# Reordering ScalarE's copies in step 1 of a gated two-network FFN, and loading the gate's weights and x's rows some steps later

**Profile.** One profiled execution on the slowest core, in us unless ns is written; L12 is line 12 of the kernel. 1 busy time (PEld: TensorE's weight loads), 2 busy tenths in 40 slices (PEclk: granted clock), 3 DMA queues, 4 the chain that ended last, 5 costly groups with the idle time before them and its releaser, 6 DMA issues.

```text
span 2017.7 us, 34984 instructions
## 1 busy us (share of the span) xinstructions
PE 2000.8 (99%) x13846; PEld 1872.7 (93%) x13846; DVE 1632.2 (81%) x1914; ACT 1198.1 (59%) x1658; POOL 81.1 (4%) x56
## 2 busy tenths in 40 slices
PE   8999999999999999999999999999999999999997
PEld 7999999999999999999999999999999999999997
DVE  6778788887887878878788787887888878888776
ACT  5555566655665556665666656665566565656653
POOL 0001000010000100001000010000100001000000
PEclk9999999999999999999999999999999999999999
DMA  6334333443334333343333442424423343233431
GB/s 214 100 95 136 104 95 95 154 126 98 95 110 148 120 95 104 111 141 116 95 120 101 136 126 84 126 95 145 133 74 121 99 158 121 86 105 121 139 95 42
DMA packets 188021, 230.88 MB, mean 114 GB/s; under 512 B 13266, under 2 KB 152530, under 8 KB 185810
## 3 DMA queue, kind: packets, MB, share of 16 engines
q1 hardware_dynamic: 187858, 228.65, 35.6%
HBM read 220.21 MB, written 8.39 MB: 113 GB/s over the span
## 4 chain that ended last, share of the span: by engine, by line
PE 95%; DVE 2%; DMA 1%; issue 1%; ACT 0%; SPq 0%; POOL 0%; DVEq 0%; POOLq 0%; ACTq 0%
PE ps_pv L272 35%; PE ps_out L281 34%; PE ps_c L272 26%; DMA a_src<-shared 1%; DVE al L540 1%; DVE gate_prod L705 0%; ACT ah L382 0%; SPq L187 0%; DVE a_src L557 0%; DVE hidl L540 0%; DVE s_out L737 0%; DVE wo0l L540 0%; ACT hidh L413 0%; DVE s_out L764 0%; DVE a_src L553 0%
## 5 line engine op out<-in xcount | busy, mean ns | idle before, releaser
L540 DVE TENSOR_TENSOR al<-a_src,ah 128x512 fp32r<-128x512 f32 (+2 forms) x385 | 543.0, 1410 | 103.3 <-ACT ah L382 99.8
L272 PE MATMUL ps_pv<-xh,al 128*128 128x256 f32 x2048 | 580.8, 284 | 3.4 <-ACT ps_pv L480 3.2
L272 PE MATMUL ps_pv<-xh,ah 128*128 128x256 f32 x2048 | 580.3, 283 | 0.0
L272 PE MATMUL ps_pv<-xl,ah 128*128 128x256 f32 x2048 | 580.2, 283 | 0.0
L382 ACT CAST ah<-a_src 128x2048 fp32r<-128x2048 f32 x381 | 453.7, 1191 | 1.9 <-DVE a_src L557 1.9
L272 PE MATMUL ps_c<-xh,al 128*128 128x256 f32 x1540 | 436.3, 283 | 1.0 <-DVE xl L540 0.6
L272 PE MATMUL ps_c<-xh,ah 128*128 128x256 f32 x1540 | 436.4, 283 | 0.0
L272 PE MATMUL ps_c<-xl,ah 128*128 128x256 f32 x1540 | 436.4, 283 | 0.0
L272 PEld LDWEIGHTS ps_pv<-xh,al 128*128 128x128 f32 x2048 | 393.7, 192 | 4.4 <-issue 4.1
L272 PEld LDWEIGHTS ps_pv<-xl,ah 128*128 128x128 f32 x2048 | 393.9, 192 | 0.0
L272 PEld LDWEIGHTS ps_pv<-xh,ah 128*128 128x128 f32 x2048 | 393.8, 192 | 0.0
(11 more groups left out here) (74 smaller groups left out, 2420.4 us busy)
## 6 DMA issues: line engine op xcount, KB each, us to landing
a_src<-shared SPq DMA_DIRECT2D x256, 256.0 KB, 3.9
a_src<-experts SPq DMA_DIRECT2D x256, 256.0 KB, 3.9
raw_wo<-shared SPq DMA_DIRECT2D x128, 256.0 KB, 2.9
raw_wo<-experts SPq DMA_DIRECT2D x128, 256.0 KB, 2.8
x_src<-x_cols SPq DMA_DIRECT2D x32, 256.0 KB, 4.7
x_res<-x_rows SPq DMA_DIRECT2D x8, 1024.0 KB, 9.1
out<-s_out SPq DMA_DIRECT2D x7, 1024.0 KB, 6.4
g_sb<-g_rows SPq DMA_DIRECT2D x1, 2048.0 KB, 8.8
```

What stands on the lines that cost most here:

```text
L272: mm = nc.tensor.matmul(ps[:, a * HALF:(a + 1) * HALF], a_op[ap][:, i, a, k, :], x_op[xp][:, j, k, :], start=(start and a == 0 and k == 0 ...
L540: nc.vector.tensor_tensor(to, of, hi.bitcast(F32), ALU.subtract).then_inc(done, 1)
```

**Old kernel.**

| what | before |
|---|---|
| median of 3 runs | 2019.01 us (2018.78 to 2020.03) |
| the profiled execution, its span | 2019.46 us, 2017.7 us |
| busy PE / DVE / ACT | 2000.8 / 1632.2 / 1198.1 us (99 / 81 / 59%) |
| granted clock over the span | 0.997 |
| granted clock, 29.2 to 32.0 us and 32.0 to 36.0 us | 0.73 and 0.76 |
| P5's, P6's, P2's last matmul in step 1 starts | 23.22, 24.66, 26.10 us |
| P7's first matmul in step 1 starts | 29.39 us |
| second layer in step 1, then P4, then step 2's P1 start | 33.74, 39.34, 40.77 us |
| 24 matmuls of two products / of a second layer, at 50 to 62 us | 2.87 / 5.73 us |
| DMA share and rate, 36.0 to 37.5 us | 1.03, 382 GB/s |
| g0 (2048 KB), x's rows (1024 KB), from issue to landing at the start | 8.8, 12.5 us |

**Computes.**

```python
def _gated_ffn(x, wi0, wi1, wo):
    g = jax.nn.gelu(x @ wi0, approximate=True)
    l = x @ wi1
    return g * l @ wo
...
share_out = _gated_ffn(hidden_states, sWi0, sWi1, sWo)
wi0 = Wi0[type_label]; wi1 = Wi1[type_label]; wo = Wo[type_label]
hg = jax.nn.gelu(jnp.einsum('bsd,bdf->bsf', hidden_states, wi0), approximate=True)
hl = jnp.einsum('bsd,bdf->bsf', hidden_states, wi1)
expert_out = jnp.einsum('bsf,bfd->bsd', hg * hl, wo)
gate_in = jnp.concatenate([expert_out[:, 0], share_out[:, 0]], axis=-1)
weights = jax.nn.softmax(jax.nn.relu(gate_in @ g0) @ g1, axis=-1)
...
return x + (expert_out * w0 + share_out * w1)
```

**Modification.** Step 1 is `n == 1`. ScalarE's cast of the second group of weights now stands behind the copy of P5, and the casts for the second layer (`hid_hi`, `wo_hi`) behind the copy of V. SyncE issues the loads of the gate's weights (g0, g1) in its step 3 and that of x's first rows in its step 5, not in step 0.

```diff
-                    if first and c == 0:
+                    if first and c == 3:
                         sp.dma_start(g0_sb[:, :, :, :], g0_rows).then_inc(gate_weights_loaded, 16)
                         sp.dma_start(g1_sb[:, :, :], g1_rows).then_inc(gate_weights_loaded, 16)
+                    if first and c == 5:
                         sp.dma_start(x_res[:, :, :], x_rows[0]).then_inc(x_res_loaded, 16)
...
                     sc.wait_ge(x_sums_done, 4)
                     nc.scalar.copy(x_op[HI][:, P7, :, :], x_src[:, P7, :, :]).then_inc(x_hi_done, 1)
-                    a_hi(1, 1, 1)
-                hid_hi(n - 1)
-                if n == 1:
-                    wo_hi(0, 0)
+                else:
+                    hid_hi(n - 1)
                 sc.wait_ge(p_done[P5], n)
                 nc.scalar.copy(p5[:, :, :], halves(ps_p5)).then_inc(p5_saved, 1)
+                if n == 1:
+                    a_hi(1, 1, 1)
                 sc.wait_ge(p_done[P6], n)
                 sc.wait_ge(p5_saved, n)
                 nc.scalar.copy(ps_p5, ps_v).then_inc(v_copied, 1)
+                if n == 1:
+                    hid_hi(0)
+                    wo_hi(0, 0)
                 a_hi(n, s, 2)
```

**Outcome.** The edit hardly moved the run time (-0.19%).

| | before | after |
|---|---|---|
| median of 18 runs each, taken side by side | 2019.41 us (2018.17 to 2022.04) | 2015.92 us (2014.65 to 2016.92) |
| ratio to before, 95% interval | | 0.9981 [0.9974, 0.9989] |
| the profiled execution, its span | 2019.46 us, 2017.7 us | 2016.26 us, 2014.5 us |

The account below looks back on a forecast made before the run. TensorE was taken to set the end, with only its waits in the first 60 us to win. 3.0 + 0.6 = 3.6, less a little, gave 3.4 us and so 2015.6 us, between 2014.3 and 2017.8.

Parts of the forecast that it names:

- V's wait: Step 1: P5's copy at about 23.55 us, V's copy at 25.05, P7 starts at about 26.5 instead of 29.4.
- What takes V's place: Step 1: VectorE's chain 0.6 us later, TensorE waits 0.9 us for wo0l; step 2 starts at 37.8, not 40.8.
- The 1.5 us of low clock: Opening, up to step 2's start: some 1.5 us of low clock, counted beside 3.0 us of wait; 3.0 us won.
- The sum: Whole kernel: 3.0 + 0.6 = 3.6 us, less a little for copies that don't line up: 3.4 us won.
- the order's term: Steps 1 and 2: ScalarE's new order starts step 2's first product 3.0 us earlier.
- the term of the loads: Step 2: without the early loads TensorE's 0.5 us wait for hidl goes, 0.6 us with its restart.
- The way to the other side: Steps 4 to 6: moved loads hold up weights, stop TensorE, drop its clock: about 2024 us; chance of slower 0.04.

**Why the prediction hit the time, and what its sum hid.**

**The main cause.** TensorE lost its time in two places of the opening: 3.0 us for the copy of V in step 1, which ScalarE had queued behind the casts for the second layer, with a clock of 0.73 to 0.76 after it; and, close behind, the second layer of step 2, which needs hidl, the low part of the hidden layer. hidl stood in VectorE's program behind sums that waited for weights, and those stood behind 3 MB of other loads (the gate's weights and x's rows). ScalarE's new order moves the first limit, the later loads move the second, and neither is worth much alone: with ScalarE's order alone the kernel took 2021.05 us, with the later loads alone 2018.56, with both 2015.92, against 2019.2 to 2019.4 before.

**V's wait: right.** The prediction let P5's copy run at 23.55 us and P7 start at 26.5, then held by a weights' operand and not by V. Measured 23.62 and 26.46. V's copy ended at 25.64 and the operand's subtraction at 26.41. The operand holds P7 by little: its first matmul starts 0.28 us after the one before it, where 0.12 us is usual. (The prediction calls it the third group's operand; the row that it reads, 24.52, is the second group's, P7 and P3.)

**What takes V's place: right.** It said that VectorE's chain would come 0.6 us later, that TensorE would wait 0.9 us for wo0l, the low part of the second layer's weights, and that step 2 would start at 37.8 instead of 40.8. Measured 0.66, 0.76 and 37.79. The 1.5 us of low clock that it counted came back too: at step 1's second layer 3.38 us are won (33.74 to 30.36), of which 2.98 are left at step 2's start. With the cast of the second group of weights put back ahead of P5's copy, the rest as changed, step 2 starts 0.59 us earlier after step 1's copy of P1 (15.35 against 15.94 us), so it is indeed this chain that gives the start.

**The sum: right with both parts in, wrong as the worth of each.** The total, 3.4 to 3.6 us, came out (3.5 by the medians, 3.56 at step 2's second layer). It was put together as 3.0 us for ScalarE's order plus 0.6 us for the loads, the latter read off as the wait for hidl seen before. With both parts in place the path shows these terms: step 2 starts 2.98 us earlier, and the 0.52 us wait for hidl behind it is gone. But the prediction did not ask what holds TensorE if it comes to hidl 3 us sooner and the loads stay. That wait was 0.5 us only because TensorE came late to it. With ScalarE's new order alone TensorE does win step 1, then waits 2.05 us for hidl and goes through the second layer at a clock that falls to 0.81 and 0.76, and the kernel is no faster than before (2021.05 us, 1.8 us slower by the medians, ratio 1.0010 [1.0000, 1.0019]). So the order's term was worth nothing without the loads, and the term of the loads depends on the order: some 0.6 us by the medians with ScalarE's old order, within the noise, and 5.1 us with the new one (2021.05 to 2015.92). The total did not depend on this split, as both parts came at once.

**How the loads reached TensorE.** VectorE's order does it and not the traffic: with ScalarE's new order, the 3 MB left in front and hidl taken ahead of the sums in step 2, VectorE waited 2.69 us for the weights, TensorE not at all for hidl, and the kernel took 2016.70 us. With ScalarE's new order alone hidl's cast was over by 41.28 and hidl ran at 46.73, 5.45 us later, behind the sums. The Trainium skill, "TensorE: Matmul & The Clock Gate", section "Architectural detail: the array is 16× 32×32, not 1× 128×128", states that ScalarE and VectorE take their queues strictly in order; this trace agrees, with those 5.45 us. "DMA: Bandwidth & Descriptors" of the Trainium skill, section "Two DMAs through the same engine are not ordered", states that within one queue of one DMA engine descriptors start in order; the traces agree in so far as the weights issued from 31.87 us on, behind the 3 MB, were used at 46.95 only (the kernel before), and those issued from 31.11 on with nothing large in front were there when VectorE came for them at 40.86 (the kernel after).

**The way to the other side: did not happen.** It was that the moved loads hold up weights in steps 4 to 6. After the change VectorE waited for no load from 60 to 140 us, and the clock stayed at 1.00 through the 0.8 and 0.3 us waits that were left in steps 1 and 2.

**What to carry to other kernels.**

A wait seen in a profile is the part of a delay that the wait before it didn't cover: before one adds the gains of two repairs, ask when the second resource would have been ready if the first repair brought the engine there earlier, and price them one after the other. Where an engine runs in program order, look at what stands ahead of the instruction that the bottleneck needs; an instruction that waits for a late load delays all behind it, and taking the needed one first can be worth nearly as much as an earlier load (here 2016.70 us against 2015.92).

**What the runs showed of the hardware that was not expected.**

The length of TensorE's wait alone doesn't tell whether the clock falls. After 3.01 us without a matmul (before) the stretch that followed was at 0.73 and 0.76; after 3.03 us, in the run with the later loads alone, it stayed at 1.00; after only 2.05 us, in the run with the new order alone, it fell to 0.81 and 0.76, and matmuls of 512 columns came 0.43 us apart, the 1.2 GHz level, instead of 0.23. That is worth 1.4 us in step 1 (4.35 against 2.95 us for P7 and P3) and makes a single profile of such a kernel a sample: what decides it stays open here.

The same queue of loads also took differently long. Step 3's weights behind the 3 MB were first used 15.1 us after the issue of the first of their four loads in the kernel before (31.87 to 46.95), 13.1 us in the run with the new order alone (31.80 to 44.86), and 13.4 us with hidl ahead of the sums (32.79 to 46.23), with VectorE waiting for them in all three. The load of g0 (2 MB) ahead of them took 8.8, 7.6 and 8.0 us to land, so a part of the difference arose before the weights' turn; its cause is not shown.
